# Output bias written by ScalarE, part loads merged, dependent VectorE steps placed singly, new engine orders

## The edit

The change has the parts below; the two options that the new code carries, `SUMMED = 0` and `LATE = 32`, leave their branches unused.

- The attention's output bias was a product of a row of ones with `bo` on TensorE, once for each part. Now `bo` is a fourth plane of `rows`, centred once on VectorE, and ScalarE copies it into the bank before the projection accumulates there.
- `up` and its bias `b2` come in one load: two loads per sequence in place of three. `load_rest` is called for each sequence, so its calls lie between others in the sync queue's order.
- Halving the gate weights moves from GpSimd to two ScalarE calls, and the bias of the gates with it. The halving of the state lies in `state_copy`, which multiplies by 0.5.
- The dependent steps of `divided`, `hidden`, `moments` and `cell_step` are called singly, with other work between many of them.
- `centre_output_weights` comes right behind `mask_queries(0)`, without the steps for `bo`.
- The orders of all four engines and of the sync queue are new. ScalarE's hold two table loads fewer.

```diff
             def output_projection(q, j):
-                pe.wait_ge(at_ready, q + 1)
+                pe.wait_ge(obias_set, q + 1)
...
-                if j == 0 and not own:
-                    pe.matmul(pr[:, q % 2, :], ones[:, :], bo[:, :], start=True, stop=True)
...
+            def output_bias(q):
+                act.wait_ge(row_centred, 1)
+                act.wait_ge(at_ready, q + 1)
+                act.activation(tiles(q), rows[:, 3:4, :].to_broadcast([P, 2, D]), ACT.Copy).then_inc(obias_set, 1)
...
+            def halved(k):
+                act.wait_ge(rest_s, 16 * len(rest_consts))
+                w = (gate_w, gate_u)[k][:, :, :, 0:2 * P].rearrange("p c u n -> p (c u) n")
+                act.activation(w, w, ACT.Copy, scale=0.5).then_inc(scaled, 1)
...
-            def load_rest(q):
+            def load_rest(q, b):
...
+                sp.dma_start(w2[half, s2, b // 2, :], up_in[bass.ds(s, 1)].rearrange("a p n -> p (a n)")).then_inc(rest_loaded[s2], 16)
-                    sp.dma_start(b2[half, s2, b // 2, :], up_b_in[bass.ds(s, 1)].rearrange("a p n -> p (a n)")).then_inc(rest_loaded[s2], 16)
...
+            load_x(1)
             load_cond(1, 0)
+            load_cond(1, 3)
             load_cond(1, 1)
-            load_x(1)
             load_cond(1, 2)
-            load_cond(1, 3)
             load_rest_consts()
             spread_q(1, 0)
+            load_rest(0, 0)
+            load_rest(0, 1)
             load_cond(2, 2)
-            load_rest(0)
             load_x(2)
+            load_rest(0, 2)
             spread_q(1, 1)
             load_cond(2, 0)
+            load_rest(0, 3)
...
-            def cell_step(n):
+            def cell_step(n, step):
...
+                if step == 0:
+                    dve.wait_ge(gate_ready, n + 1)
...
+                else:
+                    dve.wait_ge(cell, n + 1)
...
-                dve.tensor_copy(cT[:].rearrange("p c n -> p (c n)"), pct[:, :]).then_inc(ct_ready, 1)
+                dve.tensor_scalar(cT[:].rearrange("p c n -> p (c n)"), pct[:, :], 0.5, None, ALU.mult).then_inc(ct_ready, 1)
...
+            cell_step(4, 0)
+            hidden(2, 0)
+            cell_step(4, 1)
...
             add_sine(31, 1)
+            add_sine(30, 4)
+            add_sine(31, 2)
+            divided(14, 0)
+            hidden(6, 0)
+            divided(14, 1)
+            hidden(6, 1)
+            add_sine(31, 3)
+            divided(14, 2)
+            cell_step(21, 0)
+            add_sine(31, 4)
+            base(6)
+            cell_step(21, 1)
```

More of the change, by code:

```diff
@@ L142, in build @@
         wom = sb("wom", [P, KC])
[L143 to L146, removed]
+        rows = sb("rows", [P, 4, D])
         rowm = sb("rowm", [P, 1])
@@ L599, in state_turned, with summed @@
             def state_turned(n):
-                pe.wait_ge(c_ready, n + 1)
-                pe.transpose(pct[:, :], state, eye[:, :]).then_inc(ct_done, 1)
+                if n < LATE:
+                    pe.wait_ge(c_ready, n + 1)
+                    pe.transpose(pct[:, :], state, eye[:, :]).then_inc(ct_done, 1)
+                else:
+                    pe.wait_ge(cell, n + 1)
+                    if n == LATE:
+                        pe.wait_ge(half_ready, 1)
+                    pe.matmul(pct[:, :], fc[:, 1, :], eye_half[:, :], start=True, stop=False)
+                    pe.matmul(pct[:, :], fc[:, 0, :], eye[:, :], start=False, stop=True).then_inc(ct_done, 1)
+            def summed(n):
+                pe.wait_ge(sine_ready, n + 1)
+                pe.wait_ge(diag_ready, n + 1)
+                wait(pe, w_ready, n - 1)
+                for p in pairs_of(n):
+                    r = pair_in(n, p)
+                    for f in range(NF):
+                        mm = pe.matmul(pg[n % 2][:, r], diag(p, f), ang[:, n % SLOTS, f, r].bitcast(F32), start=(f == 0), stop=(f == NF - 1))
+                mm.then_inc(sum_done, 1)
             def output_part(q, j):
@@ L682, in _ @@
             condition(4, 1)
+            turn_tokens(2)
             turn_residual(0)
-            turn_tokens(2)
+            queries(2, 0)
             adapter_down(0)
+            keys(2, 0)
             adapter_up(0)
-            queries(2, 0)
-            keys(2, 0)
+            turn_normed(0)
+            queries(2, 1)
+            keys(2, 1)
+            output_part(0, 0)
             weighted(4)
             weighted(5)
-            queries(2, 1)
-            turn_normed(0)
-            keys(2, 1)
+            scores(6)
+            weighted(6)
+            weighted(7)
             input_gates(0, 0)
             input_gates(0, 1)
+            scores(7)
             state_gates(0)
[L697 to L708, removed]
+            weighted(8)
+            weighted(9)
             values(3, 0)
@@ L718, in _ @@
             weighted(11)
-            state_gates(2)
-            input_gates(3, 1)
-            scores(8)
-            turned(1)
+            state_turned(0)
+            output_part(0, 1)
+            turned(1)
+            input_gates(1, 0)
+            input_gates(1, 1)
+            input_gates(2, 0)
+            scores(8)
+            output_projection(1, 0)
+            output_projection(1, 1)
+            input_gates(2, 1)
+            state_gates(1)
+            scores(9)
             turned(2)
[L724 to L727, removed]
+            input_gates(3, 0)
             condition(5, 0)
@@ L1103, in _ @@
             angle(3, 4)
+            tokens(1)
+            tokens(2)
+            sines(1, False)
             sines(2, False)
@@ L1107, in _ @@
             keys(1, 0)
+            queries(1, 1)
             weights(0, True)
+            keys(1, 1)
             weights(1, False)
-            queries(1, 1)
-            keys(1, 1)
-            first_biases()
+            weights(2, False)
             copy_scores(4)
             copy_scores(5)
-            weights(2, False)
             weights(3, False)
+            first_biases()
             copy_scores(6)
@@ L1140, in _ @@
             angle(7, 4)
+            turned(0)
+            copy_scores(10)
+            copy_scores(11)
+            output_bias(0)
             sines(6, False)
-            tokens(3)
+            sines(7, False)
+            squares(0)
             angle(8, 2)
             angle(8, 3)
-            residual_turned(0)
+            angle(8, 4)
+            tokens(3)
             tokens(4)
-            angle(8, 4)
-            sines(7, False)
-            sines(8, False)
-            weights(4, True)
-            weights(5, False)
             angle(9, 1)
@@ L1155, in _ @@
             angle(9, 4)
-            queries(2, 0)
             angle(10, 2)
-            keys(2, 0)
-            weights(6, False)
-            weights(7, False)
-            queries(2, 1)
             angle(10, 3)
+            residual_turned(0)
             angle(10, 4)
             angle(11, 1)
+            queries(2, 0)
             angle(11, 2)
@@ L1167, in _ @@
             angle(11, 4)
-            keys(2, 1)
-            sines(9, True)
-            gates(0)
-            copy_scores(12)
-            copy_scores(13)
+            sines(8, False)
+            keys(2, 0)
+            sines(9, False)
             sines(10, False)
             sines(11, False)
+            weights(4, True)
+            weights(5, False)
+            queries(2, 1)
+            keys(2, 1)
+            weights(6, False)
+            weights(7, False)
+            halved(0)
+            copy_scores(12)
+            halved(1)
+            copy_scores(13)
+            weights(8, False)
+            weights(9, False)
+            weights(10, False)
             copy_scores(14)
@@ L1177, in _ @@
             angle(12, 2)
-            gates(1)
-            keep_output_part(0)
-            weights(8, True)
-            weights(9, False)
             angle(12, 3)
+            gates(0)
             angle(12, 4)
             angle(13, 1)
-            weights(10, False)
-            weights(11, False)
-            sines(12, True)
-            gates(2)
             angle(13, 2)
             angle(13, 3)
+            angle(13, 4)
+            weights(11, False)
+            angle(14, 2)
+            sines(12, True)
@@ L1191, in _ @@
+            turned(1)
+            keep_output_part(0)
+            output_bias(1)
+            sines(13, False)
+            angle(14, 3)
+            angle(14, 4)
             copy_scores(16)
             copy_scores(17)
-            angle(13, 4)
-            turned(1)
-            angle(14, 2)
-            angle(14, 3)
-            angle(14, 4)
+            squares(1)
+            gates(1)
             copy_scores(18)
             copy_scores(19)
-            sines(13, False)
-            squares(1)
@@ L1202, in _ @@
-            turned(2)
             angle(15, 1)
             angle(15, 2)
+            sines(14, False)
             angle(15, 3)
             angle(15, 4)
+            angle(16, 2)
             tokens(5)
-            tokens(6)
-            angle(16, 2)
```

(302 more changed lines are left out.)

918 lines of the change are left out of this document (459 added, 459 removed).

## The program it belongs to

```python
y = einsum('bnh,boh->bno', x, W[subject]) + b[subject]
q, k, v = heads(y @ Wq.T + bq), heads(y @ Wk.T + bk), heads(y @ Wv.T + bv)
sim = q @ k.T / sqrt(16) / (abs(temperature) + 0.1)
w = sigmoid(sum(alpha[f] * sin(2 * pi * sim / FREQS[f] + phi[f]) for f in range(5)))
o = (w / (sum(w) + 1e-10)) @ v
x = x + layernorm(o @ Wo.T + bo) * gamma + beta
h = relu(x @ W1[lang] + b1[lang])
z = layernorm(x + h @ W2[lang] + b2[lang]) * gamma2[lang] + beta2[lang]
for t in range(32):                      # 64 rows at a time
    f, i, g = sigmoid(z[t] @ wf.T + c @ uf.T + bf), sigmoid(z[t] @ wi.T + c @ ui.T + bi), tanh(z[t] @ wc.T + c @ uc.T + bc)
    c = f * c + i * g
out = x + tanh(z @ wo.T + c @ uo.T + bo)
```

## Where the time went without the edit

| what | value |
|---|---|
| median of 3 runs | 355.04 us (354.7 to 356.83) |
| profiled execution, its own time | 357.93 us |
| span of the profile | 356.1 us |
| busy: TensorE, VectorE, ScalarE, GpSimd | 286.7, 301.3, 267.2, 39.3 us |
| chain that ended last, by engine | VectorE 58%, TensorE 12%, issue 11%, sync queue 7%, ScalarE 6% |

### Its profile

How to read it: one execution, slowest core, us unless ns; L and a number is a source line. 1 busy time by engine, 2 the same in 40 slices (tenths; PEclk the granted TensorE clock), 3 DMA queues, 4 the chain that set the end, 5 groups by cost and what they waited for, 6 DMA issues and landing times.

```text
span 356.1 us, 7194 instructions
## 1 busy us (share of the span) xinstructions
PE 286.7 (81%) x2548; PEld 165.8 (47%) x2548; DVE 301.3 (85%) x632; ACT 267.2 (75%) x396; POOL 39.3 (11%) x49
## 2 busy tenths in 40 slices
PE   5957488347779779889898888979888898998873
PEld 5646237234335655443465454545444344543341
DVE  2178999938999999999999999999999899655356
ACT  1287698749999999999899989999998474322213
POOL 5000850010010001020200101100001300201000
PEclk9998789957999999999999999999999999999988
DMA  5488014464023380225142000000341030000006
GB/s 160 155 273 311 2 32 135 126 174 118 17 59 83 93 245 1 68 75 133 24 98 55 0 3 1 15 2 16 97 102 44 1 96 24 2 1 2 0 7 229
DMA packets 30439, 27.42 MB, mean 77 GB/s; under 512 B 10947, under 2 KB 24387, under 8 KB 30404
## 3 DMA queue, kind: packets, MB, share of 16 engines
q1 hardware_dynamic: 29828, 26.34, 25.7%
q10 hardware_dynamic: 576, 0.64, 0.7%
HBM read 23.02 MB, written 2.10 MB: 71 GB/s over the span
## 4 chain that ended last, share of the span: by engine, by line
DVE 58%; PE 12%; issue 11%; SPq 7%; ACT 6%; DMA 2%; POOL 2%; DVEq 0%; POOLq 0%; ACTq 0%
DVE sc L1497 19%; DVE ang L1482 8%; DVE ang L1473 4%; DVE sc L1495 3%; SPq L300 3%; DVE fc L1617 3%; PE pg L595 3%; DVE vz L1463 2%; PE pf L431 2%; DVE gat L1620 2%; DVE x L1551 2%; DVE stat L1581 2%; DVE b L1576 1%; PE pf L511 1%; DVE cT L1625 1%
## 5 line engine op out<-in xcount | busy, mean ns | idle before, releaser
L1497 DVE SCALAR_TENSOR_TENSOR sc<-ang,small,sc 128x512 f32<-128x512 f32 (+1 forms) x160 | 99.3, 647 | 1.1
L1014 ACT ACTIVATE ang<-ang,qs 128x2560 f32<-128x2560 int32 x32 | 77.1, 2425 | 3.1 <-DVE ang L1482 3.0
L1005 ACT ACTIVATE ang<-sc,phase 128x512 int32<-128x512 f32 (+1 forms) x126 | 73.3, 642 | 1.1 <-DVE sc L1497 1.0
L588 PE MATMUL pg<-gate_w,zT 128*64 128x384 f32 x256 | 49.8, 497 | 1.7 <-DVE zT L1612 1.0
L595 PE MATMUL pg<-gate_u,cT 128*64 128x384 f32 x256 | 47.8, 494 | 3.6 <-DVE cT L1625 3.5
L1482 DVE TENSOR_SCALAR ang<-ang 128x2560 int32<-128x2560 int32 x32 | 48.0, 1512 | 0.9 <-ACT ang L1005 0.9
L1048 ACT ACTIVATE gat<-pg 128x384 f32<-128x384 f32 x32 | 15.4, 482 | 30.7 <-PE pg L595 30.7
L1473 DVE TENSOR_SCALAR ang<-sc,phase 128x256 int32<-128x256 f32 (+1 forms) x74 | 27.8, 417 | 9.0 <-ACT sc L996 8.9
L511 PE MATMUL pf<-qm,kT 64*64 64x128 f32 x512 | 19.4, 294 | 14.7 <-DMA qm<-qT 7.3
L595 PEld LDWEIGHTS pg<-gate_u,cT 128*64 128x64 f32 x256 | 16.3, 136 | 23.5 <-issue 15.4
L996 ACT ACTIVATE sc<-pf 128x512 f32<-128x512 f32 x32 | 17.4, 590 | 11.0 <-PE pf L511 11.0
(11 more groups left out here) (115 smaller groups left out, 454.6 us busy)
## 6 DMA issues: line engine op xcount, KB each, us to landing
wc<-in_cond SPq DMA_DIRECT2D x30, 257.0 KB, 3.2
wa<-in_down SPq DMA_DIRECT2D x32, 66.0 KB, 1.9
w<-in_up SPq DMA_DIRECT2D x32, 64.2 KB, 2.2
xt<-in_xt SPq DMA_DIRECT2D x8, 256.0 KB, 3.3
b<-in_up_b SPq DMA_DIRECT2D x32, 64.0 KB, 2.2
xg<-in_x SPq DMA_DIRECT2D x3, 512.0 KB, 4.8
qm<-qT SPq DMA_DIRECT2D x48, 32.0 KB, 2.0
out_t<-go SPq DMA_DIRECT2D x6, 256.0 KB, 2.3
```

Of the source, the lines that this page charges most:

```text
L588: pe.matmul(pg[n % 2][u * L:(u + 1) * L, 0:GCOLS], zT[:, q % 2, kc, t * L:(t + 1) * L], gate_w[:, kc, u, :], start=False, stop=(kc == KC - ...
L1005: op = act.activation(ang[:, n % SLOTS, f, r], unit(n)[:, r], ACT.Identity, scale=TURN / FREQS[f], bias=phase[:, p * NF + f:p * NF + f + 1])
L1014: act.activation(a.bitcast(F32), a, ACT.Sin, scale=2 * PI_LOW / TURN, bias=qs[:, 3:4]).then_inc(sine_ready, 1)
L1497: op = dve.scalar_tensor_tensor(out=unit(n)[:, r], in0=sine, scalar=amp, in1=unit(n)[:, r], op0=ALU.mult, op1=ALU.add)
```

## Expected

VectorE was taken to set the pace from about 80 to 300 us, the sync queue before that. 355.0 - 4.5 - 4 - 1.5 + 2.5 + 1 = 348.5 us, range 341 to 354.

## Measured

Change in run time: -3.1%.

The changed kernel takes 344.62 us (median of 4 runs, 343.86 to 346.17) against 354.87 us for the kernel before (4 runs, 353.78 to 356.83). The ratio is 0.9687, 95% interval 0.9633 to 0.9741; of 354.87 us that is 11.1 us less (9.2 to 13.0). The profiled execution took 344.01 us, its span is 342.2 us; 13.9 us lie between the two spans, more than between the medians, because the profiled execution of before (357.93 us) was longer than its four timed ones.

A forecast was written before the change was run, and what follows sets the result against it.

The forecast's parts named there:

- The loads: Sync queue ahead of the second query spread: bias loads out, fourth sequence moved behind, spread about 4.5 us earlier, 4.5 us gained.
- The parted steps: VectorE: perhaps 40 dependent pairs get a stranger between them, 0.11 us each, 4 us gained.
- Centring the output weights early: VectorE: 2.5 us of centring moves to an early idle stretch, a row to centre costs 0.9 back, 1.5 us gained.
- ScalarE's added work: Eight bias writes and the halving, less two table loads: net 4.7 us on an almost full engine, charged at 2.5 us.
- One cell step more at the end: At the end of the sines one cell step more is left, costing 1 us.
- The strongest way to the other side: ScalarE's 4.7 us and later first cell step eat the gaps' gain, leftover step costs full 3.6 us: 357 us; slower 0.07.

## Review

### Why the prediction was right, and where its sum was not

The forecast was 348.5 us, 6.4 us faster, with 341 to 354 us as its range; 344.6 us came out. The direction and the range held; the time came out 3.9 us under the sum, and of its five terms only the first had both its mechanism and its size right. Two that failed, 1.5 us gained and 2.5 us charged, nearly cancel; that the sum came this near is in part luck.

The main cause of the measured 11.1 us is in two parts of nearly equal size. The first is the sync queue's loads: with the bias loads merged and one sequence's loads moved back, the second spread of the queries (eight transfers that lay out half a group's queries for the scores, ahead of which those loads stood) goes out 9.2 us after the first instead of 14.0; with the loads alone put back to their old form and place, the change lost 4.4 us. The second is that dependent VectorE steps have other work set between them, in an order that also leaves some ahead of their readers: with only those steps called together again, the change lost 4.8 us. What is left for the rest of the new orders is open: about 2 us by these ratios, nothing by the profiles, where from the first wrap to the end the change saves 12.0 us and the two undone cost 6.2 and 6.5. No run has the new orders without both parts.

- The loads, forecast at 4.5 us: right in mechanism and, in sum, in size. Undone in the changed kernel they cost 4.4 us; in two kernels with parted steps in the old orders, equal but for the loads, they brought 4.4 us; added alone to the kernel before they took 2.0% off by the ratio and 1.2% by the medians. But undone in the changed kernel they cost about 3.4 us at the second spread and 2.5 us at an adapter load that came late at 206 us, a place that the forecast did not name. The sync queue's issuing was the limit ahead of the spread: thirteen loads took 11 us to issue. The Trainium skill says in "DMA: Bandwidth & Descriptors", section "Issuing engines are not separate DMA queues", that the time to initiate a DMA is usually small beside the transfer. Here it was about a third: in the kernel before, the eight transfers of a spread took 5.2 to 6.2 us to issue, 0.65 to 0.78 us each, and landed 2.0 us after their issue.
- The parted steps, forecast as "perhaps 40" pairs of 0.11 us, entered as 4 us (the product is 4.4): the 0.11 us held (four laced steps took 0.87 us against 1.12 us unlaced, which is two pairs), the count was low (56 steps stand parted in the new order), and 4.8 us is what undoing them cost. The step that failed is the silent one, that a pair is worth this wherever a stranger is put between. With 51 pairs parted in the kernel before, in its old order, it was 1.2% slower: VectorE was busy 4.3 us less, but its waits for transposed states went from 4.1 to 8.0 us, with smaller waits growing beside them. There, between the state's last step and the copy that reads its transpose, stood 2.7 other instructions on average in the first 22 cell steps, and in nine of them none. In the new order 3.8 stand there, at least one each time, and with the steps laced the same waits are 3.5 us. The Trainium skill says in "VectorE: DVE Perf Modes", section "The DRAIN you can't avoid", that eight copies take 13.88 us with a semaphore after each as with one only at the end. No run here repeats that test; what the lacing takes away here is a wait, since an instruction that waits on its predecessor starts 0.03 to 0.04 us after its end and another one 0.07 to 0.09 us before it.
- Centring the output weights early, forecast at 1.5 us: failed, as far as the timeline shows; no run undid it alone. The 2.5 us of work did leave the place ahead of the group's first angles, but there VectorE now waits 4.17 us for the scores, where it waited 0.16 us. With the work there or not, the angles start 11.8 to 11.9 us after the first spread. Work that left a stretch bound by another engine became a wait.
- ScalarE's added work, charged at 2.5 us: failed. It was a charge by fullness, 48 of 50 us busy. With the eight bias writes taken off ScalarE and given back to TensorE, the kernel took 348.5 us, a ratio of 0.974 against 0.969: not faster. In its profile the lag behind the change is 2.6 us at 89 us and 2.6 us at 263 us, so the five writes of the fullest stretch, 3.0 us, cost nothing there. The halving of the weights, 2.5 us of ScalarE, was not taken off in any run.
- One cell step more at the end, forecast at 1 us: mis-sized. One step more is left after the last sigmoid, ten instead of nine. From the start of that sigmoid to the end of the span it was 54.1 us (301.9 to 356.1) and is 56.2 us (286.0 to 342.2), 2.1 us more.

The strongest way to the other side was that ScalarE's work and the later first cell step would reach the chain. The first cell step did come 3.6 us later (115.0 us against 111.4), but the fourth, at 153.4 us (158.1 before), was ahead already; what is left of the lag is the one step at the end, at 2.1 us and not the full 3.6.

### What to carry to other kernels

Where one queue issues everything, count its issues between two uses that the fullest engine waits for, and move or merge what stands between; this held in the old orders and in the new. Put independent work between dependent VectorE steps only if what reads the last step stands far enough behind, and test it with that reader's wait: lacing the same kinds of steps gained 4.8 us in one order and lost 1.2% in another. Charge added work on a full engine by taking it off in a run and comparing the timelines, not by the engine's busy share or its share of the chain.

### What the runs showed of the hardware

The start of the kernel varies by itself. The sixteen products of the first group, behind the same landing loads, took 1.95 us in five of the eight profiles and 3.42, 3.59 and 3.63 us in the other three; the kernel before (3.59 us) was among the three and the whole change among the five. The timeline of TensorE in the kernel before, then in the whole change:

```profile
8.88 3.59 PE L453 MATMUL pf<-wc,xg 128*64 128x256 f32 x16 [1.11 <-DMA wc<-in_cond]
```

```profile
8.59 1.95 PE L481 MATMUL pf<-wc,xg 128*64 128x256 f32 x16 [1.09 <-DMA wc<-in_cond]
```

In the kernel with the loads put back (3.63 us) and in that with the bias by TensorE (3.42 us) the granted clock averaged 0.66 from 8 to 13 us. TensorE had run the same warming products ahead of them as in the others, but was done with them sooner and sat idle for 2.23 and 2.01 us, against 0.92 to 1.37 us in the other six. In the kernel before the view shows no lower clock there and 1.11 us idle, so why its products took 3.59 us stays open. The three kernels made from the kernel before took 1.95 us for the same products. About 1.6 us of the difference between the two spans comes from this, and not from the change.

A later fall was seen too: 0.85 from 200 to 210 us with the loads put back, and 0.83 from 290 to 300 us with the bias by TensorE, in stretches where the whole change shows 1.00. The first of them has a cause in the code: VectorE waited 1.58 us there for the late adapter load, and TensorE was busy for 7.72 of the 10 us. For the second no run shows one. Single profiles of such a kernel can therefore differ by 1.6 us or more without any cause in its code.
